# Latent attention inside an eight-layer kernel: fused maxima, and queries projected, rotated and evicted for two heads at a time

## What was changed

Queries are projected, rotated and evicted for two heads at once: a PSUM bank takes both heads side by side (512 columns), and the three multiplications, the addition and the eviction work on both. This happens at every even unit. The keys are projected in two items of 512 tokens, not four of 256. The scaling, masking and row maximum of the scores become one operation for each half of the rows, which writes the negated scores; the exponential turns the sign back. The projection's last matmul, which had 64 rows, has 128 with zeros below, and the latent values stand twice side by side, so that the value matmuls have 128 columns in place of 64 and fill all rows of their bank. GpSimd normalises first and then rotates. In the block before, the output weights have four buffers, two of them in the layer's output tensor, and the loads of the rotated part's weights stand later in the queue.

```diff
 
             uv = sb("w_uv", [P, H, L])
-            HS = 4
+            HS, AHEAD = 4, 4
             wout = sb("w_out", [P, 2, HS, C])
+
+            def out_weights(c):
+
+                if c % AHEAD < 2:
+                    return wout[:, c % AHEAD]
+                return branch[:, HS * (c % AHEAD - 2):HS * (c % AHEAD - 1), :]
+
             S = {n: chip.layer_sem(keep, "mlw_" + n) for n in (
...
-                    if c == 2:
+                    if c == 4:
                         sp.wait_ge(S["a_mm"], H // 8)
                         sp.wait_ge(S["b_mm"], H // 8)
                         sp.dma_start(uk[:], d["w_q_up_rope_low6"]).then_inc(S["rope"], 16)
-                    if c == 4:
+                    if c == 6:
                         sp.wait_ge(S["rope_lo"], 1)
                         sp.dma_start(uk[0:QL2], d["w_q_up_rope_high6"]).then_inc(S["rope"], 16)
                         sp.dma_start(uk[QL2:P], d["w_q_up_rope_high6"]).then_inc(S["rope"], 16)
-                    if c >= 2:
-                        sp.wait_ge(S["vo_mm"], HS * (c - 1) // 2)
-                    sp.dma_start(wout[:, c % 2], d["w_out6"][:, c * HS:(c + 1) * HS]).then_inc(
-                        S[f"out{c % 2}"], 16)
+                    if c >= AHEAD:
+                        sp.wait_ge(S["vo_mm"], HS * (c - AHEAD + 1) // 2)
+                    sp.dma_start(out_weights(c), d["w_out6"][:, c * HS:(c + 1) * HS]).then_inc(
+                        S[f"out{c % AHEAD}"], 16)
 
             @block.tensor
             def _(pe):
...
                     for e in range(2):
                         h = 2 * j + e
                         ins = nc.tensor.matmul(bank[4 + j % 2][L * e:L * (e + 1), :], uv[:, h, :],
-                                               wout[:, c % 2, h % HS, :], start=True, stop=True)
+                                               out_weights(c)[:, h % HS, :], start=True, stop=True)
                     ins.then_inc(S["vo_mm"], 1)
...
-            wd = sb("w_down", [P, KC, 2 * P + L + DR])
+            wd = branch[:, 0:3, :].rearrange("p a b -> p (a b)").rearrange("p (k c) -> p k c", k=KC)
...
-            cq2_lo = sb("query_latent_2_lo", [QL2, TOKENS], FP32R)
-            ckv = sb("latent", [P, NT, L])
+            cq2_lo = sb("query_latent_2_lo", [P, TOKENS], FP32R)
+            ckv = sb("latent_twice", [P, NT, 2, L])
             k_t = sb("keys_t", [P, TOKENS])
-            q_t = sb("queries_t", [P, 3, SEQ])
-            rot = sb("rotated", [P, 2, SEQ])
+            q_t = sb("queries_t", [P, 3, 2, SEQ])
+            rot = sb("rotated", [P, 2, 2, SEQ])
...
-            KU = BATCHES
+            KI = BATCHES // 2
+            ITEMS = KI + UNITS // 2
+            SLOTS = 3
 
...
-                if i < KU:
-                    return k_t[:, i * SEQ:(i + 1) * SEQ]
-                return q_t[:, (i - KU) % 3, :]
+                if i < KI:
+                    return k_t[:, i * HALF:(i + 1) * HALF].rearrange("p (e s) -> p e s", s=SEQ)
+                return q_t[:, (i - KI) % SLOTS]
+
+            def both(ap):
+
+                return ap.unsqueeze(1).broadcast_to([ap.shape[0], 2, SEQ])
+
+            def slot_read(i):
+
+                return 2 * (i - KI - SLOTS + 1)
...
             def _(pe):
                 def project(i):
                     if i >= 2:
                         pe.wait_ge(S["q_rot"], i - 1)
-                    b = bank[i % 2][:, 0:SEQ]
-                    if i < KU:
+                    if i < KI:
+                        tok = slice(i * HALF, (i + 1) * HALF)
                         for k in range(KC):
-                            tok = slice(i * SEQ, (i + 1) * SEQ)
-                            ins = split_matmul(nc, b, (wd_hi[:, k, 2 * P:], wd_lo[:, k, 2 * P:]),
+                            ins = split_matmul(nc, bank[i % 2][:], (wd_hi[:, k, 2 * P:], wd_lo[:, k, 2 * P:]),
                                                (x_hi[:, k, tok], x_lo[:, k, tok]), k == 0, k == KC - 1)
                     else:
-                        bt, h = divmod(i - KU, H)
+                        if i == KI:
+                            pe.wait_ge(S["c_lo"], 2 * NH2)
+                            pe.wait_ge(S["no_low"], 1)
+                        bt, pair = divmod(i - KI, PAIRS)
                         tok = slice(bt * SEQ, (bt + 1) * SEQ)
-                        if i == KU:
-                            pe.wait_ge(S["c_lo"], 2 * NH2)
-                        split_matmul(nc, b, (wq1_hi[:, h, :], wq1_lo[:, h, :]),
-                                     (cq1_hi[:, tok], cq1_lo[:, tok]), True, False)
-
-                        nc.tensor.matmul(b, wq2[:, h, :], cq2_hi[:, tok], start=False, stop=False)
-                        ins = nc.tensor.matmul(b, wq2[0:QL2, h, :], cq2_lo[:, tok], start=False, stop=True)
+                        for e in range(2):
+                            h, b = 2 * pair + e, bank[i % 2][:, e * SEQ:(e + 1) * SEQ]
+                            split_matmul(nc, b, (wq1_hi[:, h, :], wq1_lo[:, h, :]),
+                                         (cq1_hi[:, tok], cq1_lo[:, tok]), True, False)
+
+                            nc.tensor.matmul(b, wq2[:, h, :], cq2_hi[:, tok], start=False, stop=False)
+                            ins = nc.tensor.matmul(b, wq2[:, h, :], cq2_lo[:, tok], start=False, stop=True)
                     ins.then_inc(S["q_mm"], 1)
...
                 def scores(u):
                     bt = u // H
-                    pe.wait_ge(S["q_add"], KU + u + 1)
-                    pe.wait_ge(S["q_rot"], KU + u + 1)
+                    pe.wait_ge(S["q_add"], KI + u // 2 + 1)
+                    pe.wait_ge(S["q_rot"], KI + u // 2 + 1)
                     if u >= 2:
-                        pe.wait_ge(S["biased"], u - 1)
-                    q, k = q_t[:, u % 3, :], k_t[:, bt * SEQ:(bt + 1) * SEQ]
+                        pe.wait_ge(S["maxed"], u - 1)
+                    q, k = q_t[:, u // 2 % SLOTS, u % 2, :], k_t[:, bt * SEQ:(bt + 1) * SEQ]
                     nc.tensor.matmul(bank[2 + u % 2][:, 0:P], q[:, 0:P], k[:, 0:P], start=True, stop=True)
                     nc.tensor.matmul(bank[2 + u % 2][:, P:W], q[:, P:SEQ], k, start=True, stop=True).then_inc(
                         S["s_mm"], 1)
...
                     o = bank[5]
-                    nc.tensor.matmul(o[r, 0:SEQ], ckv[:, 2 * bt, :], pt[:, u % 2, 0:SEQ], start=True, stop=False)
-                    nc.tensor.matmul(o[r, P:SEQ], ckv[:, 2 * bt + 1, :], pt[:, u % 2, SEQ:W], start=False,
+                    nc.tensor.matmul(o[:, 0:SEQ], ckv[:, 2 * bt], pt[:, u % 2, 0:SEQ], start=True, stop=False)
+                    nc.tensor.matmul(o[:, P:SEQ], ckv[:, 2 * bt + 1], pt[:, u % 2, SEQ:W], start=False,
                                      stop=True).then_inc(S["pv"], 1)
...
-                for i in range(KU + 2):
+                for i in range(KI + 2):
                     project(i)
...
-                pe.wait_ge(S["kv"], 1)
+                pe.wait_ge(S["kv"], 2)
                 for u in range(UNITS + BEHIND + 3):
                     if u < UNITS:
                         scores(u)
-                        if u + 2 < UNITS:
-                            project(KU + u + 2)
+                        if u % 2 == 0 and KI + u // 2 + 2 < ITEMS:
+                            project(KI + u // 2 + 2)
...
                 def latent(i):
 
                     act.wait_ge(S["rot"], i + 1)
-                    if i >= KU + 3:
-                        act.wait_ge(S["s_mm"], i - KU - 2)
-                    nc.scalar.activation(rope_target(i)[0:L, :], bank[i % 2][0:L, 0:SEQ], ACT.Copy).then_inc(
-                        S["q_rot"], 1)
+                    if i >= KI + SLOTS:
+                        act.wait_ge(S["s_mm"], slot_read(i))
+                    nc.scalar.activation(rope_target(i)[0:L], bank[i % 2][0:L, :].rearrange(
+                        "p (e s) -> p e s", s=SEQ), ACT.Copy).then_inc(S["q_rot"], 1)
 
                 def exp(u):
                     act.wait_ge(S["maxed"], u + 1)
                     for i, (lo, hi) in enumerate(((0, P), (P, W))):
                         ins = nc.scalar.activation(sc[:, u % RING, lo:hi], sc[:, u % RING, lo:hi], ACT.Exp,
-                                                   bias=nmax[:, u % RING, i:i + 1],
+                                                   bias=nmax[:, u % RING, i:i + 1], scale=-1.0,
                                                    accum_out=den[:, u % RING, i:i + 1])
...
-                nc.scalar.activation(ckv[:].rearrange("p t l -> p (t l)"), bank[7][:], ACT.Copy).then_inc(
-                    S["kv"], 1)
+                for twice in range(2):
+                    nc.scalar.activation(ckv[:, :, twice, :], bank[7][:].rearrange("p (t l) -> p t l", l=L),
+                                         ACT.Copy).then_inc(S["kv"], 1)
...
                 def rotate(i):
                     pool.wait_ge(S["rot"], i + 1)
-                    if i >= KU + 4:
```

(79 more changed lines are left out.)

## The computation

```python
c_q = hidden_states @ w_q_down                                  # 192 wide
q_nope = (c_q @ w_q_up_nope).reshape(b, s, H, DN).transpose(0, 2, 1, 3)
q_rope = (c_q @ w_q_up_rope).reshape(b, s, H, DR).transpose(0, 2, 1, 3)
c_kv = hidden_states @ w_kv_down                                # 64 wide
k_rope = (hidden_states @ w_k_rope)[:, None]
q_rope = _apply_rope(q_rope, inv_freq, mscale)                  # [x1*c1 - x2*s2, x1*s2 + x2*c2]
k_rope = _apply_rope(k_rope, inv_freq, mscale)
q_lat = jnp.einsum('bhsd,hdr->bhsr', q_nope, wuk)
scores = jnp.einsum('bhsr,btr->bhst', q_lat, c_kv) + jnp.einsum('bhsd,btd->bhst', q_rope, k_rope[:, 0])
scores = scores / jnp.sqrt(jnp.float32(DN + DR))
scores = jnp.where(causal, scores, jnp.finfo(scores.dtype).min)
probs = jax.nn.softmax(scores, axis=-1)
out_lat = jnp.einsum('bhst,btr->bhsr', probs, c_kv)
out = jnp.einsum('bhsr,hdr->bhsd', out_lat, wuv)                # then heads side by side, @ w_out
```

## Baseline

| | us |
|---|---|
| time, median of 3 | 2670.51 (2664.26 to 2672.71) |
| time of the profiled execution | 2669.05 |
| its span | 2667.3 |
| TensorE busy | 2276.0 (85%) |
| VectorE busy | 1506.6 (56%) |
| ScalarE busy | 1169.6 (44%) |
| GpSimd busy | 948.2 (36%) |

### Profiler output for the unedited kernel

How to read it: one execution, slowest core, us unless ns; L and a number is a source line. 1 busy time by engine, 2 the same in 40 slices (tenths; PEclk the granted TensorE clock), 3 DMA queues, 4 the chain that set the end, 5 groups by cost and what they waited for, 6 DMA issues and landing times. The chain is left out here.

```text
span 2667.3 us, 37374 instructions
## 1 busy us (share of the span) xinstructions
PE 2276.0 (85%) x13232; PEld 1649.9 (62%) x13232; DVE 1506.6 (56%) x3187; ACT 1169.6 (44%) x3027; POOL 948.2 (36%) x720
## 2 busy tenths in 40 slices
PE   6899999999977967775558857679999998899998
PEld 5787878788756842232446634466666664677776
DVE  3344444444453279998666464368889897522223
ACT  3565566556655256664530033135555555311112
POOL 4434333523203226665010010124444443455553
PEclk8999999999998979989668877689999999899999
DMA  2101010100004000000010001400000000222221
GB/s 83 40 17 40 25 40 17 40 25 19 14 14 151 1 5 1 1 0 7 1 64 2 3 18 68 173 18 1 1 1 1 1 1 1 98 95 83 93 85 56
DMA packets 20333, 93.65 MB, mean 35 GB/s; under 512 B 3314, under 2 KB 4338, under 8 KB 15778
## 3 DMA queue, kind: packets, MB, share of 16 engines
q1 hardware_dynamic: 20148, 91.26, 9.8%
HBM read 89.15 MB, written 2.10 MB: 34 GB/s over the span
## 5 line engine op out<-in xcount | busy, mean ns | idle before, releaser
L741 DVE TENSOR_TENSOR gqa_out_t_lo<-bank,gqa_out_t_hi 128x256 fp32r<-128x256 f32 x128 | 54.3, 425 | 306.7 <-ACT gqa_out_t_hi L643 306.7
L1114 PE MATMUL bank<-ssm_read_out,ident 128*128 128x512 f32 x256 | 153.0, 690 | 66.9 <-POOL ssm_read_out L1212 56.3
L1212 POOL TENSOR_TENSOR ssm_read_out<-ssm_state,ssm_c_row 128x512 f32<-128x512 f32 x128 | 167.3, 1307 | 94.0 <-DVE ssm_state L1313 89.8
L2307 POOL TENSOR_TENSOR mla_queries_t<-mla_queries_t,mla_rotated 64x256 f32<-64x256 f32 x128 | 92.7, 724 | 248.1 <-DVE mla_rotated L2351 248.1
L2467 POOL TENSOR_TENSOR moe_w_lo<-moe_weights,moe_w_hi 128x1536 fp32r<-128x1536 f32 x40 | 139.9, 3497 | 104.9 <-DVE moe_w_hi L2601 104.9
L629 ACT ACTIVATE gqa_scores<-gqa_scores,gqa_denominators 128x128 f32<-128x128 f32 (+1 forms) x256 | 102.7, 448 | 147.9 <-DVE gqa_denominators L733 147.9
L259 PE MATMUL bank<-ident,norm_normed 128*128 128x128 f32 x256 | 56.0, 402 | 121.6 <-ACT norm_normed L234 121.4
L1313 DVE TENSOR_TENSOR_SCAN ssm_state<-ssm_decay,bank 128x512 f32<-128x512 f32 x128 | 155.3, 1214 | 2.2 <-ACT ssm_decay L1196 1.6
L400 POOL TENSOR_TENSOR gqa_q_sq<-gqa_q_t 128x512 f32<-128x512 f32 x64 | 66.7, 1043 | 249.0 <-ACT gqa_q_t L598 246.3
L2274 ACT ACTIVATE mla_probs_t<-bank 128x384 f32<-128x384 f32 x128 | 62.8, 490 | 190.1 <-PE bank L2201 190.0
L2222 PE MATMUL bank<-mla_w_value_out,mla_out_t 128*128 128x512 f32 x256 | 143.5, 644 | 0.0
(11 more groups left out here) (393 smaller groups left out, 6993.2 us busy)
## 6 DMA issues: line engine op xcount, KB each, us to landing
moe_weights<-in_w SPq DMA_DIRECT2D x40, 768.0 KB, 4.2
gqa_weights<-in_Wqkv SPq DMA_DIRECT2D x8, 1536.0 KB, 6.5
gqa_weights<-in_Wo SPq DMA_DIRECT2D x8, 1024.0 KB, 4.9
mla_w_out<-in_w_out SPq DMA_DIRECT2D x8, 1024.0 KB, 7.0
mix_w_qkv<-in_Wqkv SPq DMA_DIRECT2D x3, 1024.0 KB, 5.0
mla_w_q_up_t<-in_w_q_up_nope_t SPq DMA_DIRECT2D x2, 1536.0 KB, 8.3
ffn_down_int<-in_down SPq DMA_DIRECT2D x11, 256.0 KB, 2.7
ffn_gate_int<-in_gate SPq DMA_DIRECT2D x4, 688.0 KB, 5.9
```

Of the source, the lines that this page charges most:

```text
L1114: nc.tensor.matmul(bank[Y + i][:], ident[:], hc[:, u % READS, :], start=(n == 0), stop=(n == STATES - 1)).then_inc(S["y_mm"], 1)
L1212: nc.gpsimd.tensor_tensor(hc[:, u % READS, :], hs[:, u % SCANS, :], c_row[:, (u // 2) % CS, :], ALU.mult).then_inc(S["read"], 1)
L2307: nc.gpsimd.tensor_tensor(out, out, rot[L:P, i % 2, :], ALU.add).then_inc(S["q_add"], 1)
```

## A guess before measuring

TensorE's own sequence, 3.77 us a unit, was taken to bound the attention loop. Savings of 51 us over 128 units, less 10 for a new loop, plus 7 and 1, gave 49 us: 2621 us, range 2597 to 2647.

## Measured

Change in run time: -2.3%.

The kernel after takes 2603.83 us (median; 2600.82 to 2606.12), beside 2667.39 us for the kernel before on the same chip: a ratio of 0.9768, with a 95% interval of 0.9753 to 0.9783. That is 2.3% faster, 63.6 us, where 49 us had been forecast.

The account below looks back on a forecast made before the run.

Parts of the forecast that it names:

- TensorE bounds the units: Attention loop: TensorE, busy 348 of 350 us, sets the pace; only shortening its own sequence, 3.77 us a unit, counts.
- The 64-row matmul: Projection's last matmul: steps of 0.21 and 0.32 us become 0.12, saving up to 0.29 us a unit, 0.2 taken.
- The 64-column value matmuls: Value matmuls in the attention loop: they lose about 0.2 us a unit by their shape, 0.15 taken as saved.
- Two heads per projection: Query projection in the attention loop: projecting two heads together saves some 0.05 us of waits a unit.
- The cost of the doubled rotation and eviction: Even units: evictions and copy-out wait for double-width multiplications, the next value matmul for the copy-out; costs 0.08 us a unit, 10 us.
- The forecast's list of this loop: New loop at its upper bounds: 7.6 us for two units against 7.54 now, which would end at about 2670 us.
- VectorE as a bystander: Attention loop: VectorE works 306 of 350 us, behind TensorE; fused maxima and wider rotations only take time off it.
- The weight block: Before the loop: the output product waits 15.8 us for its weights; four buffers hide some of it, 7 us.
- the wider key projection: Key projection, made wider: gives 1 us.

## Looking back

### Why the prediction was right, and where its sizes were off

The forecast was 2621 us with a range of 2597 to 2647, 49 us less than before; the kernel takes 2603.8 us, 63.6 us or 2.3% less than the 2667.4 of before. The main cause is that TensorE, which set the pace of the attention units, no longer switches between a full array and one of 64 rows or 64 columns. With everything else of the change kept and only these shapes put back, the kernel took 2656.4 us, 51 us more by the ratios to the kernel before.

- **TensorE bounds the units.** Right. In the kernel before it was busy for 249.4 of 250 us from 1850 to 2100 us, at a granted clock of 1.00, its 2.4 GHz level. With the rest of the change and the old shapes it still was busy for 250.0 of 250 us, and a pair of heads took 7.57 us where two units of before took 7.53, although VectorE had fallen from 221 to 171 us in the same stretch.
- **The 64-row matmul, forecast at 0.2 us a unit.** Undersized. Its two steps fell from 0.21 and 0.32 us to 0.12 each, and the first transpose behind it also lost its extra 0.05: 0.34 us. The prediction put a third of the gap down to waits of the transposes, and there were none: with full shapes the gap closes to that of its neighbours. With the 64 rows put back alone the kernel took 2640.1 us, 36 us more.
- **The 64-column value matmuls, forecast at 0.15 us a unit.** Undersized. The step into them fell from 0.20 to 0.11 us, between the two from 0.48 to 0.43, the step out from 0.31 to 0.22, and the output product behind them, whose own shape did not change, from 0.96 to 0.86: 0.33 us in all. The prediction had counted the steps at the value matmuls alone and taken off some for waits.
- **Two heads per projection, forecast at 0.05 us of waits saved.** Wrong. With the shapes and the fused maxima but single heads a unit takes 3.09 us, and pairs take the same when ScalarE's order lets them run unstalled (6.18 us for two). Together TensorE's sequence shrank by 0.68 us a unit, from 3.77 to 3.09, not by 0.4: about 87 us over 128 units, not 51.
- **The cost of the doubled rotation and eviction, forecast at 0.08 us a unit, 10 us.** The mechanism, a loop through the other engines that binds, was right. Counted against TensorE's own sequence the cost is 0.30 us a unit, a pair taking 6.77 us with it and 6.18 without. What binds is a closed loop: from the odd unit's value matmul through the output product to the next scores (1.59 us from start to start), these scores (0.47), the projection of two heads up to the first multiplication (1.58), three multiplications (2.13), the eviction (0.50), and the copy-out up to the next odd unit's value matmul (0.51), 6.78 us in all. The forecast's list of this loop came to 7.6 us at most; it had one head's projection (1.07) where the loop holds two, and the multiplications at 2.57. Moving ScalarE's copy-out ahead of the query eviction, and nothing else, broke the loop and took the kernel to 2568.3 us, 36 us less.
- **Two errors offset each other, and not by chance alone.** 87 gained and 38 lost leave 49 in the steady units, by the pair lengths above; the trace gives 51.8 us from the first unit to the last, and the forecast had 41. Once the loop binds, a pair takes as long as the loop, and what TensorE does beside it costs nothing. The forecast's terms put a pair at 6.90 us (twice 3.77 less 0.40 plus 0.08), close to the loop's 6.77, and TensorE's sequence at 6.74, where it is 6.18: it had the length that decides nearly right, and the one behind it wrong.
- **VectorE as a bystander.** Right for the kernel before, and only half the story. With the array shapes alone the kernel gained 29.5 us and VectorE became the limit at 3.46 us a unit. Everything else alone gained 9.9. Together they gave 63.6: 22 to 24 us, by the ratios or by the times, come only when both are there. More than one relief of VectorE serves: with the fused maxima and single heads the kernel takes 2581.2 us, with pairs, GpSimd's new order and no fused maxima 2616.2. The pairing is thus not what the gain rests on, and in the order that it has here it costs more than it gives. GpSimd's new order alone, on top of the shapes, was not tried.
- **The weight block, forecast at 7 us, and the wider key projection, forecast at 1.** The block itself, from its first matmul to the next block's first load, fell from 59.8 to 50.4 us, 9.4 less, but the setup behind it, up to the first scores on VectorE, grew from 34.0 to 38.1. Net 5.3 us. Of the 4.1 us, 1.6 lie in the wait for the first load, 6.5 us where it was 4.9; it took 4.7 in another kernel with the same block, so its length does not hang on the change alone. The other 2.5 come with the pairs: from the first operation on that load to the first scores the kernels with pairs and the wider key projection took 31.4 to 32.5 us, those with single heads 29.1 to 29.9, with or without the second copy of the latents. So the wider key projection shows no gain. Which part of the pairs' setup costs this was not tried.

The Trainium skill, "TensorEngine Tiling (Array Packing)", section Key Properties, states that changing the tiling mode drains the TensorE. The trace agrees that a change of shape costs time: about 0.1 us at each of the steps 0.21 to 0.12, 0.20 to 0.11 and 0.31 to 0.22, and 0.2 us at the step of 0.32. That the array drains meanwhile, no row shows by itself.

### What to carry to other kernels

Where TensorE is busy all the time, compare the start-to-start steps of its matmuls with their neighbours of full shape: padding a 64-row operand with zeros, or doubling a 64-column one, took 0.68 us from a 3.77 us unit here and added no work to any other engine inside the loop. Before counting such a gain, add up the next engine's list for one unit (here 3.46 us against 3.09), since it becomes the limit. And when operations are merged into larger ones, follow the chain that they stand in until it closes (here 6.78 us against TensorE's own 6.18), and look at what stands behind them in the same engine's program order: a 0.37 us copy behind a 0.59 us eviction cost 36 us, and its place alone gave it back.

### What the runs showed of the hardware

The output product behind the 64-column matmuls had the same shape before and after, yet its step to the next matmul fell from 0.96 to 0.86 us. With 64 rows put back it stays at 0.86, and with 64 rows and 64 columns it is 0.96 again: part of this shape switch is paid by the instruction behind.

The rows of TensorE's weight loads (PEld) show where the time of a switch lies. The 64-row matmul before, and the same matmul with 128 rows after:

```profile
2020.20 0.18 PEld L2179 LDWEIGHTS bank<-mla_query_latent_lo,mla_w_query 64*128 64x128 f32 x1
2020.20 0.38 PE L2179 MATMUL bank<-mla_query_latent_lo,mla_w_query 64*128 64x256 f32 x1
```

```profile
1910.91 0.19 PEld L2198 LDWEIGHTS bank<-mla_query_latent_lo,mla_w_query 128*128 128x128 f32 x1
```

With 128 rows the weights start to load 0.11 us ahead of their matmul (1911.02); with 64 rows the load and the matmul have the same start. The output product behind the 64-column matmuls shows the same: its load starts with it before (1908.79 both) and 0.11 us ahead of it after (1905.24 and 1905.35).

VectorE's normalisation (128x128) took 659 ns in the mean from 1850 to 2100 us before, 662 with the shapes alone and 295 in the kernel after, with the same operands. The timeline of shapes and fused maxima with single heads, where the operation is still slow (660), shows it beside GpSimd:

```profile
1907.71 0.72 POOL L2308 TENSOR_TENSOR mla_queries_t<-mla_queries_t,mla_rotated 64x256 f32<-64x256 f32 x1 [1.27 <-DVE mla_rotated L2353]
1907.86 0.66 DVE L2373 TENSOR_SCALAR mla_scores<-mla_scores,mla_denominators 128x128 f32<-128x128 f32 x1
```

It starts 0.15 us into GpSimd's addition and ends 0.09 us after it. In the kernel after GpSimd normalises first, and the two operations no longer begin so:

```profile
1906.91 0.29 DVE L2391 TENSOR_SCALAR mla_scores<-mla_scores,mla_denominators 128x128 f32<-128x128 f32 x1
1906.97 1.02 POOL L2332 TENSOR_SCALAR mla_scores<-mla_scores,mla_denominators 128x256 f32<-128x256 f32 x1 [3.24 <-DVE mla_denominators L2388]
```

Here VectorE is first and keeps its 0.29 us, and GpSimd's operation takes 1.02 us where it mostly took 0.93 before. The Trainium skill, "SBUF — State Buffer", section Who interferes with whom, states that VectorE in a two-port mode contends with GpSimd: whichever of the two issues first gets their shared pair of ports for the whole instruction, and the other blocks. The first pair of rows agrees; in the second GpSimd takes 0.09 us longer, although the operations overlap by 0.23. Which mode VectorE was in, no run here shows.

GpSimd's new order does not free VectorE by itself. With that order kept and the fused maxima left out, the mean is 595 ns: in nearly every second unit the operation takes 0.94 or 0.95 us. One of these starts at 1908.00, 0.41 us into GpSimd's addition of 1.27 us, and ends 0.09 us after it. With the order kept and the old shapes it is 714 ns. What counts in these rows is what GpSimd is doing when VectorE arrives. With the shapes alone 0.37 of VectorE's 3.46 us a unit are such waiting (0.66 less 0.29); without it the round would be about 3.1 us, an estimate, no longer than TensorE's 3.09.
